# Exponents of the mixer's decays from one product of 32 rows over a table in memory

## Chip, cores and metric

One core of one Trainium2 chip runs the whole program. The metric is the device time of one execution in microseconds; the median of three runs of the kernel before is 1855.97 us.

## What is computed

A hybrid block over 2 sequences of 2048 tokens with 256 channels: a state-space mixer, a mixture of eight experts (two for each token), an attention over heads, and the experts again, each added to its input. The change is in the mixer. Its core, cut to what matters:

```python
dt = softplus(dt + dt_bias);  A = -exp(A_log)             # 8 heads of 64 channels, state of 128
def step(h, inp):
    dA_t, dtx_t, B_t, C_t = inp                           # dA = exp(dt * A)
    h = h * dA_t[:, :, None, None] + dtx_t[..., None] * B_t[:, None, None, :]
    y = jnp.einsum('bhpn,bn->bhp', h, C_t)
    return (h, y)
y = ssd_scan(dt, A, x, Bm, Cm) + D * x
y = rms_norm(y * silu(z)) * norm_w;  out = y @ W_out.T
```

The kernel computes the recurrence in chunks of 128 tokens. Within a chunk the weight of token j in the output of token i is exp(cum_i - cum_j + log dt_j), where cum is the running sum of dt * A, times the product of C_i and B_j, for each of the 8 heads, and zero for j after i.

## The kernel before

The mixer runs over 16 chunks c of 128 tokens; each chunk has two halves b (the two sequences), numbered q = 2c + b. Every engine has its own program `mixer(c, n)`, which works on chunk c and prepares chunk n = c + 1; the order within each engine is written out by hand, and engines meet through semaphores (`M["..."]`). Chunks 0 to 3 and 15 are written out; 4 to 14 run in a loop. From chunk 3 on the engines also split the raw expert weights into two rounded parts (L1540, L1782, L938, L947) and normalise finished rows (L1521).

TensorE's order in a chunk is: projections of chunk n (`xbc`, L244 to L246, 36 products of 256 columns), the output product of the half before (`mix_out`), `decay(c, 1)` (L1904, L1907), `z(c, 0)`, `x_back(c, 0)` (transposes, L1888, L1889), B times C (L1896), `from_state` (L1915), `x_back(c, 1)`, `increment` (L1921), `within` (L1929), `z(c, 1)`, the same three for the second half, a transposition of normalised rows (L1960), `y_back(c, 0)` (L1941), `decay(n, 0)`, `mix_out(c, 0)`, `y_back(c, 1)`.

`decay` fills two PSUM banks (BK[3], BK[4]), four heads in each, with the exponents. For each bank there is one bf16 product that writes the mask, and then one f32 product per head of 128 columns, whose stationary operand is one column of dt * A (ANOW) spread over 128 columns and whose moving operand is the triangular matrix. ScalarE's `decays` (L1470) takes the exponential of each head in an instruction of its own, with cum_j and log dt_j as a bias of each partition (PNC). GpSimd copies the 16 columns of dt * A of a chunk into ANOW (L1755).

ScalarE's order is `pre(n)` (L1455, L1459: bias, scale and copy of the projections out of PSUM), `xs(c, 0)` (L1504, L1505), `zs` (L1496), `xs(c, 1)`, `decays(c, 1)`, the square of the half before (L1484), the rounding of raw weights, `zs(c, 1)`, normalised rows (L1521), `yt(c, 0)` (L1478), `decays(n, 0)`, the copies of outputs (L1489), `yt(c, 1)`, and `xc(n)` (L1510, SiLU). VectorE runs the 18 taps of the convolution (L1111) in pieces between the mask (L1126), `from_state` (L1135), `increment` (L1151), `within` (L1144), `outputs` (L1157, L1160) and `rest` (L1166). GpSimd runs `inputs` (L1772, L1775) and `state` (L1765). The sync engine's queue (SP) loads and stores rows and raw weights in a round of its own per chunk (L957 to L976).

Ahead of the mixer, dt * A (PA), its running sums and the biases (PNC) are computed for all chunks at once; a barrier of all engines follows.

Of the kernel before, what the change touches and what calls it, by code (L numbers as in the profile page):

```python
# [12 lines left out]
P = 128  # L13
NC = L // P
# [34 lines left out]
def hybrid_block(nc: bass.Bass, u, w_in, conv_w, conv_b, dt_bias, a_log, d_skip, norm_w, w_mix_out,  # L49
# [8 lines left out]
    with ctx:  # L58
# [91 lines left out]
        dve_step, act_step, pool_step, pe_step = sem("dve_step"), sem("act_step"), sem("pool_step"), sem("pe_step")  # L150
# [4 lines left out]
        zeroed = sem("zeroed")  # L155

# [3 lines left out]
        w_split = nc.dram_tensor("w_split", [E, EW // HF, P, HF], f32, kind="Internal").ap()  # L160
        in_parts = lambda ap: ap.rearrange("p (j n) -> p j n", n=HF)
# [37 lines left out]
        ANOW = take(2 * H).rearrange("p (b h) -> p b h", b=2)  # L199
# [12 lines left out]
        LOGITS0 = X[:, 2 * D + 4 * HALF:2 * D + 4 * HALF + NQ * E]  # L212
        UNITS = E + E // 2
# [132 lines left out]
        def norm_pe(pe, N, dest):  # L346
# [33 lines left out]
            "act_in", "act_out", "cum", "a_now", "xts", "xbc", "taken", "tapped", "xc", "z", "zs", "rg", "bc",  # L380
# [206 lines left out]
        def route_pe(pe, f):  # L587
# [49 lines left out]
            "w0", "w1", "w2", "w3", "w4", "w_part", "w_hi", "w_lo", "xh", "tr", "xt", "xd", "xth", "split", "kd", "vd", "q0", "q1",  # L637
# [269 lines left out]
        def _(sp):  # L907
# [7 lines left out]
            for dst, src in ((DTB, dt_bias), (ALG, a_log), (DSK, d_skip), (ROUTE_B[:, 0:E], b_route),  # L915
# [3 lines left out]
                         w_route.rearrange("(k p) n -> p k n", p=P)).then_inc(loaded_small, 16)  # L919
            barrier(sp)  # L920
# [65 lines left out]
            for s in range(3):  # L986
# [5 lines left out]
                         w_v_rows.rearrange("(k p) n -> p k n", p=P)).then_inc(A["w4"], 16)  # L992
# [42 lines left out]
        def _(dve):  # L1035
# [216 lines left out]
            st(dve.memset(LN4, 1.0))  # L1252
            mixer(None, 0)
# [175 lines left out]
        def _(act):  # L1429
# [35 lines left out]
            def decays(c, b):  # L1465
# [76 lines left out]
            def mixer(c, n):  # L1542
# [30 lines left out]
                st.clear()  # L1573
            mixer(None, 0)
# [18 lines left out]
            def round_weights(j):  # L1593
                act.wait_ge(A[f"w{j}"], 16)
# [138 lines left out]
        def _(pool):  # L1733
            st = Steps(pool, pool_step)
            st(pool.memset(DX, 0.0))
            DXZ = DX.rearrange("p b n -> p (b n)")
            st.after()
# [3 lines left out]
            st.clear()  # L1741
# [10 lines left out]
            def prepare(n):  # L1752

                need(pool, M["rg"], 2 * n)
# [448 lines left out]
```

## Time and profile before

| | |
|---|---|
| median of 3 runs | 1855.97 us (1854.76 to 1856.77) |
| profiled execution | 1857.58 us, its span 1855.8 us |
| TensorE, VectorE, ScalarE, GpSimd busy | 87%, 71%, 43%, 40% of the span |
| mean granted clock of TensorE | 0.948 |
| mixer | from 86.8 us (barrier) to about 557 us |

The mixer is about a quarter of the span. Times in the trace are microseconds from the span's start. Busy spans on TensorE overlap, as its products are pipelined: the distance from one start to the next tells what one costs. In a timeline, consecutive instructions of one line are merged (x8 is eight of them), and the brackets give the idle time ahead of them and what ended it. The queue of an engine is named with a q (SPq). "MATMUL ... 128x128 f32 x8" at L1907 stands for four products of the program, each recorded as two.

### The profile page before, as it was taken

The page shows a single profiled execution, that of the slowest core. Times are in us where ns is not written, and L with a number is a line of the kernel's source. Part 1 is how long each engine was busy: PE and PEld are TensorE (multiplying, and loading weights), DVE is VectorE, ACT ScalarE, POOL GpSimd, SP SyncE. Part 2 cuts the span into 40 slices and gives each one's busy share as a digit, 9 for nine tenths or more (in the row PEclk, how much of TensorE's full clock was granted, in tenths as well). Part 3 has the DMA queues.
Part 4 walks back from the last instruction along what each step waited for, and adds up shares of the span by engine and source line. Part 5 has one row for each costly group of instructions (what it writes and reads, how often), then busy time and mean ns, then how long its engine had stood idle before and what let it go on. Part 6 is the DMA issues. An engine that isn't in the chain of part 4 may idle for free. (4 is left out here: it accounts for less than half of the span.)

```text
span 1855.8 us, 35792 instructions
## 1 busy us (share of the span) xinstructions
PE 1611.6 (87%) x9680; PEld 1365.9 (74%) x9681; DVE 1323.7 (71%) x3042; ACT 795.0 (43%) x1648; POOL 738.8 (40%) x845
## 2 busy tenths in 40 slices
PE   3799999999873899999995799999994899989997
PEld 3778778778753677777774588888883677777776
DVE  6368888888858567667664577777768666667665
ACT  2478888888840222222231344444430222222221
POOL 2222544544510455555574222112110455555554
PEclk9999999999975899999998899999995899999999
DMA  4000333443445445453533203100002155453532
GB/s 150 29 1 23 124 133 132 154 139 130 153 142 207 132 114 119 103 129 72 139 67 61 97 24 108 39 28 23 23 29 105 36 118 114 91 137 74 127 78 41
DMA packets 119554, 173.60 MB, mean 94 GB/s; under 512 B 20912, under 2 KB 74416, under 8 KB 119120
## 3 DMA queue, kind: packets, MB, share of 16 engines
q1 hardware_dynamic: 92096, 134.76, 22.1%
q0 software_dynamic: 27408, 38.22, 12.6%
q8 instruction: 25, 0.41, 0.1%
q14 instruction: 25, 0.20, 0.0%
HBM read 111.73 MB, written 61.21 MB: 93 GB/s over the span
## 5 line engine op out<-in xcount | busy, mean ns | idle before, releaser
L765 ACT ACTIVATE HIDDEN_HI<-BK 128x512 fp32r<-128x512 f32 x142 | 85.0, 598 | 554.8 <-PE BK L732 554.8
L719 PE MATMUL BK<-RING,TOKENS_HI 128*128 x568 | 242.3, 427 | 2.3 <-SPq L557 2.3
L722 PE MATMUL BK<-RING,TOKENS_HI 128*128 x568 | 230.3, 405 | 4.0 <-issue 4.0
L725 PE MATMUL BK<-RING,TOKENS_LO 128*128 x568 | 227.7, 401 | 0.0
L244 PE MATMUL BK<-RING,HIDDEN_HI 128*128 x568 | 169.6, 299 | 3.5 <-DVE HIDDEN_LO L845 3.1
L685 POOL COPY IDC<-IDX 128x1 int32 (+1 forms) x142 | 103.2, 727 | 150.1 <-DVEq L147 130.1
L245 PE MATMUL BK<-RING,HIDDEN_HI 128*128 x568 | 161.3, 284 | 0.0
L687 POOL DMA_INDIRECT KEEP<-xn_dram,IDC x142 | 144.7, 1019 | 41.0 <-POOL IDC L685 41.0
L246 PE MATMUL BK<-RING,HIDDEN_LO 128*128 x568 | 159.3, 280 | 0.0
L1111 DVE SCALAR_TENSOR_TENSOR PHASE<-PHASE 128x256 f32<-128x256 f32 x288 | 124.7, 495 | 28.7 <-ACT PHASE L1459 28.7
L1822 POOL TENSOR_TENSOR KEEP<-KEEP,PHASE 128x512 f32<-128x512 f32 x32 | 40.0, 1251 | 246.3 <-PE BK L2059 245.0
L244 PEld LDWEIGHTS BK<-RING,HIDDEN_HI 128*128 128x128 f32 x568 | 108.7, 191 | 38.6 <-issue 36.4
L722 PEld LDWEIGHTS BK<-RING,TOKENS_HI 128*128 128x128 f32 x568 | 108.6, 191 | 27.6 <-issue 12.4
L698 POOL DMA_INDIRECT out<-KEEP,IDC x71 | 114.0, 1605 | 36.7 <-POOL IDC L696 32.9
L698 POOL DMA_INDIRECT acc_dram<-KEEP,IDC x71 | 113.4, 1597 | 32.5 <-POOL IDC L696 30.5
L725 PEld LDWEIGHTS BK<-RING,TOKENS_LO 128*128 128x128 f32 x568 | 108.6, 191 | 21.1
L719 PEld LDWEIGHTS BK<-RING,TOKENS_HI 128*128 128x128 f32 x568 | 108.3, 191 | 20.2 <-issue 2.5
L696 POOL COPY IDC<-IDX 128x1 int32 (+1 forms) x142 | 26.0, 183 | 242.9 <-DVE KEEP L801 203.1
L1772 POOL TENSOR_TENSOR PHASE<-PHASE 128x512 f32<-128x512 f32 x32 | 34.1, 1067 | 221.1 <-ACT PHASE L1505 221.1
L788 DVE TENSOR_TENSOR KEEP<-BK,X 128x512 f32<-128x512 f32 x142 | 97.4, 686 | 32.4 <-PE BK L725 31.8
L777 DVE COPY GATE<-KEEP 128x1 f32 x142 | 21.8, 154 | 133.0 <-PE BK L725 133.0
L793 DVE SCALAR_TENSOR_TENSOR KEEP<-KEEP,GATE 128x512 f32<-128x512 f32 x142 | 106.7, 752 | 12.9
(306 smaller groups left out, 4827.3 us busy)
## 6 DMA issues: line engine op xcount, KB each, us to landing
RING<-w_split SPq DMA_DIRECT2D x96, 512.0 KB, 4.3
X<-in_w SPq DMA_DIRECT2D x24, 512.0 KB, 3.6
w_split<-SPLIT_HI SPq DMA_DIRECT2D x24, 512.0 KB, 3.5
w_split<-SPLIT_LO SPq DMA_DIRECT2D x24, 512.0 KB, 4.3
X<-in_b SPq DMA_DIRECT2D x2, 4096.0 KB, 15.7
X<-in_u SPq DMA_DIRECT2D x2, 2048.0 KB, 12.4
X<-in_u SPq DMA_DIRECT2D x16, 256.0 KB, 2.9
acc_dram<-KEEP SPq DMA_DIRECT2D x16, 256.0 KB, 3.2
```

What stands on the lines that cost most here:

```text
L244: pe.matmul(out, hi, w_hi, start=start, stop=False)
L245: pe.matmul(out, hi, w_lo, start=False, stop=False)
L246: return pe.matmul(out, lo, w_hi, start=False, stop=stop)
L685: st(eng.tensor_copy(IDC[:, p:p + 1], IDX[:, ds(t, 1)]))
L687: eng.indirect_dma_start(out=XG[:, p, :], out_offset=None, in_=xn_dram, in_offset=bass.IndirectOffsetOnAxis(ap=IDC[:, p:p + 1], axis=0)).t ...
L698: eng.indirect_dma_start(out=acc, out_offset=bass.IndirectOffsetOnAxis(ap=IDC[:, 2 + p:3 + p], axis=0), in_=YO[:, p, :], in_offset=None, c ...
L719: eng.matmul(out, XFH[:, p, x], hi, start=k == 0, stop=False)
L722: eng.matmul(out, XFH[:, p, x], lo, start=False, stop=False)
L725: i = eng.matmul(out, XFL[:, p, x], hi, start=False, stop=k == KD - 1)
L788: eng.tensor_tensor(HB[:, p], BK[2 * p + 1][:, :], B1[:, ds(e, 1), HF:2 * HF], ALU.add).then_inc(r["hb"], 1)
L793: eng.scalar_tensor_tensor(HB[:, p], HB[:, p], GATE[:, p:p + 1], HA[:, p], ALU.mult, ALU.mult).then_inc(r["gated"], 1)
L1111: ins = dve.scalar_tensor_tensor(ACC[:, m], XB[:, m, :, s:s + P], CW[:, m, s:s + 1], ACC[:, m], ALU.mult, ALU.add)
```

## The change

The running sums are kept as rows in a table in memory. Ahead of the barrier the sync queue zeroes the table `cum_rows`, and TensorE computes, besides the sums that it had, the running sums with (half, head) on partitions and the transposed biases, all in BK[4]. After the barrier ScalarE rounds these to ROWHI and VectorE takes the remainder ROWLO; the sync queue stores both. A row of the table is 9 x 128 long, so that a read of eight rows at a stride shorter by one block gives a block-diagonal tile of 8 rows by 8 x 128 columns. For each half it loads the tile of the high part, of the low part (DMOVE), and the rows of biases, high and low (DSTAY). The rest of DSTAY is ones, and the rest of DMOVE a block-diagonal of ones. One product of 32 rows and 512 columns then gives cum_i - cum_j + log dt_j for four heads.

In `decay`, the four f32 products per bank become that one product. In `decays`, eight exponentials with a bias become two of 128x512 without. ANOW and GpSimd's copy go. The sync queue gets two waits on `rg` and eight transfers at the head of each round. The semaphore `w4` of the attention's weights is merged with `w3`, and a step counter that TensorE's expert phase did not use goes.

```diff
+        decay_here = [sem(f"decay_here{b}") for b in range(2)]
+        HB_ = (H + 1) * P
+        cum_rows = nc.dram_tensor("cum_rows", [2, (NQ + 1) * H, HB_], f32, kind="Internal").ap()
+        start_rows = nc.dram_tensor("start_rows", [2, NQ * H, P], f32, kind="Internal").ap()
...
+            sp.wait_ge(zero_ready, 1)
+            whole = cum_rows.rearrange("s r n -> (s r n)").rearrange("(p n) -> p n", p=P)
+            zeros, cols = DX.rearrange("p b n -> p (b n)"), whole.shape[1]
+            for at in range(0, cols, 2 * DI):
+                w = min(2 * DI, cols - at)
+                sp.dma_start(whole[:, at:at + w], zeros[:, 0:w]).then_inc(table, 16)
+            sp.wait_ge(table, 16 * -(-cols // (2 * DI)))
+            sp.dma_start(cum_rows[0, NQ * H:, 0:P], CST[0:H, C_ONE:C_ONE + P]).then_inc(table, 16)
             barrier(sp)
...
+            def rows_of(s, q):
+                flat = cum_rows[s].rearrange("r n -> (r n)").rearrange("(q n) -> q n", n=H * HB_)
+                return flat[q, 0:H * H * P].rearrange("(h n) -> h n", h=H)
+
+            def store_rows_of_decay():
+                sp.wait_ge(M["rows"], 3)
+                for s, rows in enumerate((ROWHI, ROWLO)):
+                    sp.dma_start(cum_rows[s, 0:NQ * H, 0:P].rearrange("(m p) n -> p m n", p=P),
+                                 rows[:, 0:2 * P].bitcast(f32).rearrange("p (m n) -> p m n", m=2)).then_inc(table, 16)
+                    sp.dma_start(start_rows[s].rearrange("(m p) n -> p m n", p=P),
+                                 rows[:, 2 * P:].bitcast(f32).rearrange("p (m n) -> p m n", m=2)).then_inc(table, 16)
+                sp.wait_ge(table, 16 * 10)
+                for b in range(2):
+                    for s in range(2):
+                        sp.dma_start(DMOVE[(2 + s) * H:(3 + s) * H, b].bitcast(f32), rows_of(0, NQ)).then_inc(decay_here[b], 16)
+
+            def load_decay(q):
+                b = q % 2
+                for s in range(2):
+                    sp.dma_start(DMOVE[s * H:(s + 1) * H, b].bitcast(f32), rows_of(s, q)).then_inc(decay_here[b], 16)
+                    sp.dma_start(DSTAY[(2 + s) * H:(3 + s) * H, b].bitcast(f32), start_rows[s, H * q:H * q + H, :]
+                                 ).then_inc(decay_here[b], 16)
...
+            store_rows_of_decay()
+            for q in range(2):
+                load_decay(q)
             load_sum(0)
...
             for c in range(NC + 3):
                 n = c - 3
+                if c + 1 < NC:
+                    for b in range(2):
+                        sp.wait_ge(M["rg"], 2 * c + b + 1)
+                        load_decay(2 * c + 2 + b)
...
             st(dve.memset(LN4, 1.0))
+            dve.tensor_copy(DSTAY[0:4 * H], CST[0:4 * H, C_ONE:C_ONE + P].unsqueeze(1).broadcast_to([4 * H, 2, P])
+                            ).then_inc(M["rows"], 1)
+            dve.wait_ge(M["rows"], 2)
+            dve.tensor_tensor(ROWLO, BK[4][:, :], ROWHI.bitcast(f32), ALU.subtract).then_inc(M["rows"], 1)
...
-                for h in range(H):
-                    i = act.activation(LM[:, b, h], BK[3 + h // 4][:, (h % 4) * P:(h % 4 + 1) * P], ACT.Exp,
-                                       bias=PNC[:, ds(q * 8 + h, 1)])
+                for g in range(2):
+                    i = act.activation(LM[:, b, 4 * g:4 * g + 4], BK[3 + g][:, :].rearrange("p (h i) -> p h i", h=4), ACT.Exp)
...
+            act.wait_ge(M["cum"], 2)
+            act.activation(ROWHI, BK[4][:, :], ACT.Copy).then_inc(M["rows"], 1)
             mixer(None, 0)
...
-                act.wait_ge(A[f"w{j}"], 16)
+                act.wait_ge(A[f"w{j}"], 32 if j == 3 else 16)
...
-                need(pool, M["rg"], 2 * n)
-                pool.tensor_copy(ANOW.rearrange("p b h -> p (b h)"), PA[:, ds(16 * n, 16)]).then_inc(M["a_now"], 1)
...
+            for m in range(2):
+                pe.matmul(BK[4][:, m * P:(m + 1) * P], PA[:, m * P:(m + 1) * P], CST[:, C_UP:C_UP + P], start=True, stop=True)
+            pe.wait_ge(M["act_in"], 3)
+            for m in range(2):
+                i = pe.transpose(BK[4][:, (2 + m) * P:(3 + m) * P], PNC[:, m * P:(m + 1) * P], ident)
+            i.then_inc(M["cum"], 1)
             barrier(pe)
...
-                pe.wait_ge(M["a_now"], c + 1)
+                pe.wait_ge(decay_here[b], 64 * c + 96)
...
-                    for h in range(4):
-                        i = pe.matmul(BK[3 + g][:, h * P:(h + 1) * P], ANOW[:, b, 4 * g + h:4 * g + h + 1].broadcast_to([P, P]),
-                                      CST[:, C_UP:C_UP + P], start=False, stop=h == 3)
+                    i = pe.matmul(BK[3 + g][:, :], DSTAY[0:4 * H, b], DMOVE[0:4 * H, b, g * 4 * P:(g + 1) * 4 * P],
+                                  start=False, stop=True)
```

## Rows read from the trace of the kernel before

**Rows 1.** Table by stage, one steady chunk: busy us of each engine, granted clock, DMA share, GB/s.

```profile
278.75:306.62 27.87, 26.32 (x185) 22.45 (x184) 24.29 (x54) 24.26 (x53) 13.85 (x14) 1.00 0.42 141
```

**Rows 2.** Waits, 130 to 500 us: waiter, releaser, us in total, times, longest.

```profile
DVE PHASE L1151 <- POOL PHASE L1765: 18.2, 14, 1.3
...
DVE MIX_YT_LO L1166 <- ACT MIX_YT_HI L1478: 6.0, 11, 0.6
```

**Rows 3.** Timeline of VectorE (start, us, engine, line, operation, idle before and releaser).

```profile
295.03 1.68 DVE L1111 SCALAR_TENSOR_TENSOR PHASE<-PHASE 128x256 f32<-128x256 f32 x4 [0.60 <-ACT PHASE L1459]
...
299.75 0.69 DVE L1151 TENSOR_TENSOR PHASE<-PHASE,BK 128x512 f32<-128x512 f32 x1 [1.31 <-POOL PHASE L1765]
...
308.18 0.69 DVE L1166 TENSOR_TENSOR MIX_YT_LO<-BK,MIX_YT_HI 128x512 fp32r<-128x512 f32 x1 [0.54 <-ACT MIX_YT_HI L1478]
```

**Rows 4.** Timeline of ScalarE, the same chunk.

```profile
288.81 1.49 ACT L1510 ACTIVATE PHASE<-PHASE 128x1536 f32<-128x1536 f32 x1 [1.33 <-DVE PHASE L1111]
...
294.35 0.65 ACT L1459 ACTIVATE PHASE<-BK 128x512 f32<-128x512 f32 x1
295.57 0.28 ACT L1504 ACTIVATE PHASE<-BK 128x128 f32<-128x128 f32 x1 [0.57 <-PE BK L1889]
295.74 0.59 ACT L1505 ACTIVATE PHASE<-BK 128x512 f32<-128x512 f32 x1
296.22 0.61 ACT L1496 ACTIVATE PHASE<-BK 128x512 f32<-128x512 f32 x1
...
299.56 2.18 ACT L1470 ACTIVATE W<-BK,PHASE 128x128 f32<-128x128 f32 x8
...
307.55 0.60 ACT L1478 ACTIVATE MIX_YT_HI<-BK 128x512 fp32r<-128x512 f32 x1
```

**Rows 5.** Timeline of TensorE, the same chunk.

```profile
291.04 0.39 PE L1904 MATMUL BK<-CST 128*128 128x512 bf16 x1
291.27 1.05 PE L1907 MATMUL BK<-CST,PHASE 128*128 128x128 f32 x8
...
293.18 0.48 PE L244 MATMUL BK<-MIX_IN_HI,MIX_XTS_HI 128*128 128x512 f32 x1
293.50 0.40 PE L245 MATMUL BK<-MIX_IN_LO,MIX_XTS_HI 128*128 128x512 f32 x1
293.74 0.39 PE L246 MATMUL BK<-MIX_IN_HI,MIX_XTS_LO 128*128 128x512 f32 x1
...
294.67 0.60 PE L1888 MATMUL BK<-CST,PHASE 128*128 128x128 f32 x4
...
307.15 0.38 PE L1904 MATMUL BK<-CST 128*128 128x512 bf16 x1
```

**Rows 6.** Timeline of GpSimd, the same chunk.

```profile
296.60 1.04 POOL L1772 TENSOR_TENSOR PHASE<-PHASE 128x512 f32<-128x512 f32 x1 [12.73 <-ACT PHASE L1505]
...
298.60 1.04 POOL L1765 TENSOR_TENSOR PHASE<-PHASE 128x512 f32<-128x512 f32 x1
```

**Rows 7.** Timeline of the sync engine's queue, the same chunk.

```profile
300.70 0.35 SPq L938 DMA_DIRECT2D X<-in_w  x1
308.84 0.36 SPq L947 DMA_DIRECT2D w_split<-SPLIT_HI  x1
```

**Rows 8.** Timelines after the first barrier: sync queue, TensorE, ScalarE.

```profile
86.83 0.38 SPq L924 DMA_DIRECT2D X<-in_u  x1
...
92.94 0.39 PE L1904 MATMUL BK<-CST 128*128 128x512 bf16 x1
...
101.93 1.49 ACT L1510 ACTIVATE PHASE<-PHASE 128x1536 f32<-128x1536 f32 x1 [3.08 <-DVE PHASE L1111]
```

**Rows 9.** DMA issues by tile: count, KB each, median us to landing.

```profile
PHASE<-in_dt_bias SPq DMA_DIRECT2D x1, 4.0 KB, 3.1
...
X<-in_w SPq DMA_DIRECT2D x2, 512.0 KB, 3.6
```

**Rows 10.** Timeline of TensorE at the start of the last chunk.

```profile
512.25 0.58 PE L244 MATMUL BK<-MIX_OUT_HI,MIX_YT_HI 128*128 128x256 f32 x1 [4.24 <-DVE MIX_YT_LO L1166]
```

More of the change, by code:

```diff
@@ L148, in barrier @@
             eng.wait_ge(bar, 5 * n)
[L150 removed]
+        dve_step, act_step, pool_step = sem("dve_step"), sem("act_step"), sem("pool_step")
         loaded_small, loaded_b = sem("loaded_small"), sem("loaded_b")
@@ L155, in hybrid_block @@
         zeroed = sem("zeroed")
+        zero_ready, table = sem("zero_ready"), sem("table")
+        decay_here = [sem(f"decay_here{b}") for b in range(2)]
         xn_dram = nc.dram_tensor("xn_dram", [NTOK + P, XW], f32, kind="Internal").ap()
@@ L198, in hybrid_block @@
         SS = take(NQ)
-        ANOW = take(2 * H).rearrange("p (b h) -> p b h", b=2)
         MB = CST[:, C_MASK:C_MASK + P].bitcast(bf16)
@@ L212, in hybrid_block @@
         LOGITS0 = X[:, 2 * D + 4 * HALF:2 * D + 4 * HALF + NQ * E]
+        at_x = 2 * D + 4 * HALF + NQ * E
+        ROWHI, ROWLO = (rounded(n, "X", at_x + i * 4 * P, 4 * P) for i, n in enumerate(("ROW_HI", "ROW_LO")))
+        DMOVE = rounded("DECAY_MOVING", "X", at_x + 8 * P, 2 * H * P).rearrange("p (b n) -> p b n", b=2)
+        DSTAY = rounded("DECAY_STATIONARY", "X", at_x + 8 * P + 2 * H * P, 2 * P).rearrange("p (b n) -> p b n", b=2)
+        assert at_x + 8 * P + 2 * H * P + 2 * P <= NQ * D
         UNITS = E + E // 2
@@ L379, in hybrid_block @@
         M = {n: sem("mix_" + n) for n in (
-            "act_in", "act_out", "cum", "a_now", "xts", "xbc", "taken", "tapped", "xc", "z", "zs", "rg", "bc",
+            "act_in", "act_out", "cum", "rows", "xts", "xbc", "taken", "tapped", "xc", "z", "zs", "rg", "bc",
             "decay", "masked", "y2", "st", "y1", "y2_read", "y1_read", "st_read", "y", "scaled", "ytr", "yth", "yt", "po", "po_out",
@@ L636, in hybrid_block @@
         A = {n: sem("att_" + n) for n in (
-            "w0", "w1", "w2", "w3", "w4", "w_part", "w_hi", "w_lo", "xh", "tr", "xt", "xd", "xth", "split", "kd", "vd", "q0", "q1",
+            "w0", "w1", "w2", "w3", "w_part", "w_hi", "w_lo", "xh", "tr", "xt", "xd", "xth", "split", "kd", "vd", "q0", "q1",
             "kds", "vds", "prod", "sin", "sexp", "spr", "out0", "out1", "otr", "oth", "ot", "po", "x3",
@@ L991, in _ @@
             sp.dma_start(WVR.rearrange("p (k n) -> p k n", k=KA),
-                         w_v_rows.rearrange("(k p) n -> p k n", p=P)).then_inc(A["w4"], 16)
+                         w_v_rows.rearrange("(k p) n -> p k n", p=P)).then_inc(A["w3"], 16)
             for s, src in enumerate((ln_w, ln_b)):
@@ L1734, in _ @@
             st = Steps(pool, pool_step)
-            st(pool.memset(DX, 0.0))
+            pool.memset(DX, 0.0).then_inc(zero_ready, 1)
             DXZ = DX.rearrange("p b n -> p (b n)")
-            st.after()
+            pool.wait_ge(zero_ready, 1)
             for dst in (xn_dram, acc_dram, out):
@@ L2022, in _ @@
             barrier(pe)
-            st = Steps(pe, pe_step)
-            experts("pe", pe, st, 0, acc_dram)
+            experts("pe", pe, None, 0, acc_dram)
             barrier(pe)
@@ L2064, in combine @@
                 pe.wait_ge(A["w3"], 16)
-                pe.wait_ge(A["w4"], 16)
+                pe.wait_ge(A["w3"], 32)
                 for m in range(KD):
@@ L2148, in _ @@
             barrier(pe)
-            experts("pe", pe, st, 1, out)
+            experts("pe", pe, None, 1, out)
             barrier(pe)
```

1 line of the change is left out of this document (removed).

## The prediction

> **What bounds the kernel now.** I read four things in this order: the table by stage, to see whether one engine fills the mixer's chunks; the waits, to see whose idle time recurs; the timelines of VectorE, ScalarE, TensorE and GpSimd over one chunk, to follow each wait to its source; and the sync queue, for room for new transfers. One chunk of the steady loop lasts 27.87 us. TensorE is busy for 26.32 us of it, VectorE and ScalarE for 24.3 us each, at a granted clock of 1.00 [rows 1]. TensorE looks like the bound, but its spans overlap (a 512-column product takes 0.40 us and the next one starts 0.24 us later, [rows 5]), so its busy time overstates its work. The waits show what closes the loop. VectorE's taps end and release ScalarE's SiLU at 288.81 [rows 4]; ScalarE then runs without a gap to the last copy of the next chunk's projections, 294.35 + 0.65 = 295.00 [rows 4]; VectorE's next chunk starts at 295.03 [rows 3], and 27.87 us later the same again. In that loop VectorE stands idle twice: 1.3 us ahead of L1151, for GpSimd's scaled state, and 0.54 us ahead of L1166, for ScalarE's copy of the transposed output [rows 2, 3]. These two waits, and not TensorE's work as such, are what this change can take out.
>
> **The first wait, followed back.** L1151 at 299.75 waits for GpSimd's third operation (298.60 + 1.04); GpSimd had been idle until 296.60, when ScalarE's copy of x was there [rows 6]. ScalarE was itself idle for 0.57 us until TensorE had transposed x (L1889) [rows 4]; that transposition starts at 294.67 [rows 5]. Ahead of it in TensorE's program stand decay(c, 1), from 291.04, and z(c, 0), from 293.18 [rows 5].
>
> *TensorE's part.* Decay(c, 1) takes 293.18 - 291.04 = 2.14 us. It has two groups, each with one masked bf16 product (the next instruction starts 0.23 us later) and four f32 products, shown as eight [rows 5]. In the new form each group is the mask and one product of 512 columns. No row shows a product of 32 rows. The nearest is the 512-column product of rounded operands with 128 rows, at 293.74 - 293.50 = 0.24 us [rows 5]. Bounds: nothing gained if it ran like the four that it replaces (1.07 us per group less 0.23 = 0.84 us), and 0.24 us above; I take 0.24, because operand kind and column count are the same. New decay: 2 x (0.23 + 0.24) = 0.94, say 1.0 us; saved 1.15 us per call. The Trainium skill (TensorE: Matmul & The Clock Gate, Back-to-back issue gap) makes the gap depend on the columns alone, N / 2.4 + 2.5 ns, so 32 rows would cost what 128 do, an estimated 0.22 us from that formula; by it the sum moves by 0.04 us a call.
>
> TensorE's 1.15 us are only worth what ScalarE can use. ScalarE is not free for x before 295.0, so exactly its 0.57 us of idle time go. GpSimd moves by 0.57, its third result by 0.57, and L1151's wait falls from 1.31 to 0.74 us. What is late next there is ScalarE's own run to 295.0, which is untouched.
>
> **The second wait.** L1166 at 308.18 waits for the copy at 307.55, the end of a run of ScalarE without gaps from the second copy of x on [rows 3, 4]. In that run lie the eight exponentials of decays(c, 1), 2.18 us [rows 4]. New: two of 128x512 from PSUM. The nearest price is the start of the copy L1505 to the start of L1496, 296.22 - 295.74 = 0.48 us [rows 4]; bounds 0.48 and 0.61, taken 0.52, so 1.05 us, saved 1.1 us. With the second copy of x some 0.2 us earlier too, ScalarE arrives about 1.3 us earlier, VectorE 0.57 us earlier: the wait of 0.54 us goes. What is late next is TensorE's transposition of y, which now starts at once after within(c, 1) and ends about 1.1 us earlier than before; it just keeps pace. Saved per chunk: 0.57 + 0.54 = 1.11 us. The other call, decays(n, 0), saves as much on TensorE and ScalarE and gives nothing: ScalarE waits 1.33 us for VectorE's taps behind it [rows 4].
>
> **What is costed at nothing.** GpSimd's copy of the exponents goes; the two casts behind it have until the next chunk's z, so nothing follows. The zeroing of the table (five transfers), the ones row and SyncE's wait stand ahead of the first barrier, in which SyncE had nothing to issue until 86.83 [rows 8]. The two sums and two transposes that TensorE gains stand beside ScalarE's last exponentials ahead of the barrier. The merged semaphore in the attention's weight load only makes ScalarE wait for a load issued far earlier. If one of these covers were missing, it would cost about 1 us once.
>
> **SyncE in the steady loop.** Load_decay(2c+2) and (2c+3) are eight transfers at the head of SyncE's round, behind the raw weights' load at 300.70 and ahead of store_split at 308.84 [rows 7]. An issue costs 0.35 to 0.38 us [rows 7, 8], so 3 us in all, in a hole of 7.8 us. The two new waits (on decay(c, 1) of 291.04 and on the call half a chunk ahead of it) are over by then; behind them stand the stores of split weights. The rows needed by decay(n, 0) leave from 301.1 to 302.5, behind 512 KB of raw weights (3.6 us to landing); a 4 KB load landed in 3.1 us [rows 9]; so they are there by 304.5 to 306. The product wants them at 307.15 - 1.1 = 306.0 [rows 5]. That is close, but TensorE can be 0.7 us late there for nothing: its decay would end at 307.0, and the transposed output that it takes next is ready at 308.18 + 0.69 - 1.11 = 307.76 [rows 3]. Costed at 0.
>
> **Start-up, which the change makes longer.** The barrier opens at 86.8 and the first decay started at 92.94 [rows 8]. New chain: ScalarE's rounding 0.6, VectorE's remainder 0.7, four stores of together 512 KB issued in 1.5 us, the last landing in 3.6 us (the nearest row is a 512 KB load, [rows 9]), then eight loads issued in 2.7 us and 3.1 us for the last: 88.2, 89.7, 93.3, 96.0, 99.1. The first decay is thus 6 us late. Behind it stand on TensorE the projections of chunk 1 and on ScalarE the SiLU of chunk 0, which was only due at 101.93 because it waits for taps [rows 8]. TensorE will have stood for 6 us and will run its first products at half rate, as after 4.24 us of idle time in the last chunk (a 256-column product of 0.58 us, [rows 10]). Its decay then takes 1.9 us in place of 2.14, the exponentials 1.05 in place of 2.18, so they end 6.2 - 0.2 - 1.1 = 4.9 us later; ScalarE had 3.08 us of idle time ahead of the SiLU [rows 8], which is then 1.8 us late. I take +2 us; bounds 0 (rows there by 95) and +6 (all of the delay passed on). The Trainium skill (DMA: Bandwidth & Descriptors, Anatomy of one DMA) gives each transfer a fixed cost of about 2 us; by that the two hops would be an estimated 4 us in place of 3.6 + 3.1 = 6.7, and the SiLU on time.
>
> **Last chunk.** There VectorE has no taps left and follows TensorE, which restarts slowly after an idle 4.24 us [rows 10]; a shorter decay is worth between 1.15 us in full and 2.3 us at half rate. I take 1.7 us.
>
> **Sum.** Chunks 3 to 14: 12 x 1.11 = 13.3. Chunks 1 and 2, where the wait ahead of L1166 is absent: 2 x 0.57 = 1.1. Last chunk 1.7. Start-up -2.0. Together 14.1 us. The profiled execution, 1857.58 us with a span of 1855.8, would become 1843.5; the median of the runs shown is 1.6 us below it, so 1855.97 - 14.1 = 1841.9. I say 1842.
>
> **Rivals.**
> (a) *Only the first wait goes.* ScalarE's second rounding of raw weights stands in the run ahead of 307.55 and would move up to about 304.8, and its load, issued at 300.70, lands 3.6 us later [rows 7, 9]: 0.5 us of room. If that, or rows that land past 308, holds ScalarE or TensorE, the second 0.54 us stays: 14 x 0.57 + 1.7 - 2 = 7.7 us, 1848.3. Chance 0.15.
> (b) *More is gained.* ScalarE and GpSimd being earlier, VectorE's operations meet less of GpSimd's memory traffic, up to 0.4 us a chunk, and the start-up is free: 14.1 + 4.8 + 2 = 21 us, 1835. Chance 0.12.
> (c) *It does not do what it says on TensorE:* the product of 32 rows is decomposed like the f32 ones. Then TensorE gains nothing and only the exponentials' 0.54 us are left: 12 x 0.54 + 0.6 - 2 = 5 us, 1851. Against it: operands are written as rounded values, like those of the projections. Chance 0.05.
> (d) *Slower: TensorE's clock falls in each chunk.* It has 1.15 us less to do twice a chunk. Today a chunk has at most 27.87 - 26.32 = 1.55 us of idle time at a granted 1.00 [rows 1]; if all of it met with 1.15 us ahead of y_back(c, 1), TensorE would stand for 2.7 us, and the fall is seen after 4.24 us [rows 10]. If 2.7 us were enough (the point from which it decides), the 36 projections behind it, 0.12 us each by half of the 0.24 us of 512 columns [rows 5], would take 4.3 us longer and x would come 4.3 - 1.15 = 3.1 us later than now, less the 0.57 us that ScalarE has to spare: +2.5 us a chunk, 12 x 2.5 = 30 us, 1886. Chance 0.04. The same page on the clock gate says that an idle array drops to 1.2 GHz; this is the place where it would bite.
> (e) *Slower or level through the rows:* if SyncE's loads land over 9 us after issue, each chunk loses what it gained and more; beyond that point 1 us costs 1 us. The 3.1 us of a small load speak against it [rows 9]. At 1 us beyond: 1857 to 1861. Chance 0.07, half of it within 0.2%.
>
> **How the numbers follow.** Forecast 0.57, with its own range 1838 to 1847. The measurement tells 0.2%, 3.7 us, from no change: faster is below 1852.3. Forecast, (a), (b) and most of (c) are faster: about 0.86; I leave 0.07 for level and 0.07 for slower. The range reaches from (b) to the near end of (c): 1834 to 1852; outside lie (d), (e) and the ends.
>
> **What would show it.** After: steady period 26.7 to 26.9 us; the wait ahead of L1151 near 0.75 us and that ahead of L1166 gone; ScalarE's wait for L1889 gone; the product with 32 rows 0.24 us after the mask's; no wait of TensorE for decay_here in the loop; first decay near 99. The forecast is wrong if the period is still 27.8, if TensorE's clock in the chunks is below 1.00, or if TensorE waits for rows in each chunk.

## The result, and the profile after

The changed kernel takes 1850.7 us (median of 20 runs), the kernel before 1855.3 us on the same chip: ratio 0.9976, 95% interval 0.9967 to 0.9984. It is faster, by a third of what was forecast: 4.6 us in place of 14.1. In the two profiled executions the spans are 1855.8 and 1849.5 us. 2.6 us of these 6.3 lie in the mixer, whose last product starts at 556.63 us before and at 554.05 after. The rest lies behind it, in code that the change leaves as it is. That part takes 1291 to 1300 us in the executions profiled below, without order, so nothing is read from it.

One steady chunk in the table by stage, which answers to [rows 1] (length, then busy us of TensorE, its weight loads, VectorE, ScalarE, GpSimd, then clock, DMA share, GB/s):

```profile
278.75:306.34 27.59, 25.31 (x157) 19.37 (x156) 25.52 (x54) 22.35 (x41) 14.54 (x13) 1.00 0.43 148
```

The period fell by 0.28 us, from 27.87 to 27.59, where 1.11 was forecast. TensorE and ScalarE have 1.0 and 1.9 us less to do. VectorE, which lost no instruction, is busy for 1.2 us more, and GpSimd for 0.7 us more though it lost its copy. The waits from 130 to 500 us say that what was to go did go; the row for L1166 (now L1213) is not there any more, and this one answers to the first of [rows 2] (L1151 is now L1198):

```profile
DVE PHASE L1198 <- POOL PHASE L1814: 3.0, 11, 0.3
```

15.2 us less of the one wait and 6.0 us of the other, and only 2.6 us of mixer. The timeline of VectorE over the same chunk (as [rows 3]; L1158 are the taps, L1173 the mask, L1204 and L1207 the outputs) shows what took their place:

```profile
296.70 2.46 DVE L1158 SCALAR_TENSOR_TENSOR PHASE<-PHASE 128x256 f32<-128x256 f32 x4 [0.59 <-ACT PHASE L1510]
299.09 1.21 DVE L1173 TENSOR_TENSOR W<-W,BK 128x1024 f32<-128x1024 f32 x1
...
301.17 0.69 DVE L1198 TENSOR_TENSOR PHASE<-PHASE,BK 128x512 f32<-128x512 f32 x1 [0.27 <-POOL PHASE L1814]
...
309.18 0.68 DVE L1213 TENSOR_TENSOR MIX_YT_LO<-BK,MIX_YT_HI 128x512 fp32r<-128x512 f32 x1
309.78 1.19 DVE L1204 TENSOR_TENSOR PHASE<-PHASE 128x512 f32<-128x512 f32 x1
311.07 1.59 DVE L1207 TENSOR_TENSOR PHASE<-PHASE 128x512 f32<-128x512 f32 x1
312.58 5.45 DVE L1158 SCALAR_TENSOR_TENSOR PHASE<-PHASE 128x256 f32<-128x256 f32 x11
```

For the second half of the chunk the kernel before has:

```profile
308.79 1.81 DVE L1157 TENSOR_TENSOR PHASE<-PHASE 128x512 f32<-128x512 f32 x1
310.71 1.58 DVE L1160 TENSOR_TENSOR PHASE<-PHASE 128x512 f32<-128x512 f32 x1
312.21 4.43 DVE L1111 SCALAR_TENSOR_TENSOR PHASE<-PHASE 128x256 f32<-128x256 f32 x11
```

The first four taps take 2.46 us in place of 1.68 [rows 3], the last eleven 5.45 in place of 4.43. Counted from start to start, the account of the chunk is (us, after less before): first taps +0.80, the stretch with the wait ahead of L1198 -1.05, outputs of the first half +0.18, the stretch with the wait ahead of L1213 -0.60, outputs of the second half, where L1204 fell from 1.81 to 1.19, -0.62, last taps +1.00. The sum is -0.29, the 0.28 of the period. One of the four taps, with what GpSimd does beside it (two timelines, the same stretch):

```profile
297.89 1.27 DVE L1158 SCALAR_TENSOR_TENSOR PHASE<-PHASE 128x256 f32<-128x256 f32 x1
```

```profile
297.63 1.25 POOL L1821 TENSOR_TENSOR PHASE<-PHASE 128x512 f32<-128x512 f32 x1 [11.44 <-ACT PHASE L1555]
298.84 1.22 POOL L1824 TENSOR_TENSOR PHASE<-PHASE 128x512 f32<-128x512 f32 x1
300.03 1.03 POOL L1814 TENSOR_TENSOR PHASE<-PHASE 128x512 f32<-128x512 f32 x1
```

A tap takes 0.48 us alone. This one is issued 0.26 us into GpSimd's operation and ends after it; GpSimd's own operation is longer too, 1.25 us where the one of [rows 6] took 1.04. In the kernel before, GpSimd began 1.57 us after VectorE's chunk start, as the last of the four taps ended and the mask began (1.59 us after it), which reads PSUM. Now it begins 0.93 us after it, among the taps. GpSimd now begins 0.64 us earlier within the chunk than before; this earlier arrival, which was meant to save time, is what made them meet.

In ScalarE's and TensorE's timelines the forecast steps are there, with one size off (as [rows 4, 5]; L1554 is the copy of x, L1521 the exponentials, L1959 the mask, L1961 the product of 32 rows):

```profile
296.02 0.65 ACT L1510 ACTIVATE PHASE<-BK 128x512 f32<-128x512 f32 x1
296.60 0.28 ACT L1554 ACTIVATE PHASE<-BK 128x128 f32<-128x128 f32 x1
...
300.96 1.09 ACT L1521 ACTIVATE W<-BK 128x512 f32<-128x512 f32 x2
```

```profile
292.71 0.39 PE L1959 MATMUL BK<-CST 128*128 128x512 bf16 x1
293.02 0.49 PE L1961 MATMUL BK<-DECAY_MOVING,DECAY_STATIONARY 32*128 32x512 f32 x1
293.45 0.39 PE L1959 MATMUL BK<-CST 128*128 128x512 bf16 x1
293.77 0.50 PE L1961 MATMUL BK<-DECAY_MOVING,DECAY_STATIONARY 32*128 32x512 f32 x1
294.20 0.50 PE L253 MATMUL BK<-MIX_IN_HI,MIX_XTS_HI 128*128 128x512 f32 x1
```

ScalarE's idle 0.57 us is gone and the exponentials take 1.09 us. A call of `decay` takes 294.20 - 292.71 = 1.49 us, not 1.0: 0.31 us from mask to product, 0.43 us from product to what follows.

Chunks 1 and 2, where no raw weights are split yet, lost time, and so did chunk 3 (28.26 us in place of 27.72). The same stretch of VectorE's timeline in chunk 2, before:

```profile
158.67 1.68 DVE L1111 SCALAR_TENSOR_TENSOR PHASE<-PHASE 128x256 f32<-128x256 f32 x4 [1.33 <-ACT PHASE L1459]
...
163.35 0.69 DVE L1151 TENSOR_TENSOR PHASE<-PHASE,BK 128x512 f32<-128x512 f32 x1 [1.27 <-POOL PHASE L1765]
...
183.67 1.68 DVE L1111 SCALAR_TENSOR_TENSOR PHASE<-PHASE 128x256 f32<-128x256 f32 x4 [1.00 <-ACT PHASE L1459]
```

and after:

```profile
159.88 3.24 DVE L1158 SCALAR_TENSOR_TENSOR PHASE<-PHASE 128x256 f32<-128x256 f32 x4 [1.33 <-ACT PHASE L1510]
...
164.78 0.67 DVE L1198 TENSOR_TENSOR PHASE<-PHASE,BK 128x512 f32<-128x512 f32 x1
```

The wait of 1.27 us is gone, and the four taps cost 1.56 us more; the chunk takes 185.65 - 159.88 = 25.77 us in place of 25.00. VectorE's chunk starts, before and after, give the whole account: 107.80 and 108.37 (chunk 0, start-up +0.57), 133.67 and 134.13, 158.67 and 159.88, 183.67 and 185.65, 211.39 and 213.91 (chunk 4, 2.52 behind by now), then 0.28 us back per chunk, to 490.00 and 489.72 (chunk 14). TensorE starts the last chunk at 512.25 and 511.69 and ends it 2.6 us earlier, so the last chunk gains 2.0 us.

At the start, the sync queue and TensorE (as [rows 8]):

```profile
88.65 0.39 SPq L960 DMA_DIRECT2D cum_rows<-ROW_HI  x1
...
92.08 1.29 SPq L967 DMA_DIRECT2D DECAY_MOVING<-cum_rows  x4
```

```profile
96.22 0.39 PE L1959 MATMUL BK<-CST 128*128 128x512 bf16 x1 [2.54 <-DMA DECAY_STATIONARY<-start_rows]
```

The first decay starts at 96.22, 3.3 us later than before, not 6. The last store is issued at 90.13 and the stores are done by 92.08; the last row that the first half needs is issued at 94.44.

### The profile page after: what moved, and what is told of

Same layout as the page of the kernel before. It is cut to its first block and busy times, and to the rows that moved or that the text cites. A ratio compares the mean times of both kernels' runs of the same rounds, so it can differ in the third digit from the quotient of the medians.

```text
span 1849.5 us, 34669 instructions
## 1 busy us (share of the span) xinstructions
PE 1594.1 (86%) x9238; PEld 1315.9 (71%) x9239; DVE 1345.1 (73%) x3044; ACT 763.6 (41%) x1457; POOL 745.2 (40%) x829
## 5 line engine op out<-in xcount | busy, mean ns | idle before, releaser
L1158 DVE SCALAR_TENSOR_TENSOR PHASE<-PHASE 128x256 f32<-128x256 f32 x288 | 149.7, 583 | 27.6 <-ACT PHASE L1510 27.6
```

What stands on the lines that cost most here:

```text
L1158: ins = dve.scalar_tensor_tensor(ACC[:, m], XB[:, m, :, s:s + P], CW[:, m, s:s + 1], ACC[:, m], ALU.mult, ALU.add)
```

## The experiments

The theory, T1: VectorE's operations with two operands in SBUF and GpSimd's operations take turns, a whole instruction at a time, so that a wait taken out comes back as longer instructions wherever the new timing makes them meet. The Trainium skill (SBUF — State Buffer, Who interferes with whom) states this as a rule: the pair of ports that the two share is a lock held for the whole instruction, and a VectorE instruction with two inputs in SBUF contends with a GpSimd instruction that reads SBUF. The rows above agree: a tap of 0.48 us took 1.27, while L1173 and L1182, with an operand in PSUM, kept 1.21 and 0.68 us everywhere. That GpSimd's operation beside it lengthens as well, 1.04 to 1.25 us, fits a lock that it waits for in turn. The one that is issued first keeps its time: in the kernel with both moves, below, VectorE's output of 300.26 takes 0.68 us and GpSimd's operation of 300.31 takes 1.54. The rivals are T2, the new transfers of rows slow VectorE, and T3, something else sets the period and the longer instructions only fill idle time.

**Take GpSimd's subtractions out, in both kernels.** These are the largest operations that VectorE meets, four of 128x512 per chunk. The same edit in the kernel before is e12. Both leave out the low parts of the split expert weights (the high parts are stored in their place).

```diff
-                for i in range(2):
-                    x = slice(i * 512, (i + 1) * 512)
-                    ins = pool.tensor_tensor(RAWLO[:, h, x], RAW[:, h, x], RAWHI[:, h, x].bitcast(f32), ALU.subtract)
+                ins = pool.tensor_tensor(GATE[:, h:h + 1], CST[:, 0:1], CST[:, 0:1], ALU.subtract)
...
-                    for w, to in ((RAWHI, at), (RAWLO, at + lo)):
+                    for w, to in ((RAWHI, at), (RAWHI, at + lo)):
```

> The changed kernel; GpSimd's subtractions for the low parts of the expert weights are left out (the high parts are stored twice), so four operations of 1.39 us per chunk are gone from GpSimd in chunks 3 to 14. Theory 1 (VectorE's operations with two operands in SBUF and GpSimd's operations take turns as whole instructions; the waits that the change removed came back as such turns): the eleven taps fall from 5.46 to 4.43 us, the products ahead of them (1.19 and 1.58 us) to 0.68 each, the first four taps stay at 2.46; the period falls from 27.59 by up to 2.4 us to 25.2 to 26, the time by 18 to 29 us to 1822 to 1833. Theory 2 (the new row transfers slow VectorE): taps stay at 5.46 us, time stays near 1850.7. Theory 3 (something else sets the period, collisions only fill slack): taps are fast, the period stays at 27.6, time 1850.

> The kernel before the change, with GpSimd's subtractions for the low parts of the expert weights left out in the same way as in e2_no_low_parts (the high parts are stored twice). Compared with that run (1822.4 us) it tells what the change is worth where GpSimd's splitting cannot be met. Theory 1 (turns between VectorE and GpSimd gave the gain back): VectorE's two products of 1.81 and 1.58 us fall to 0.68, the period from 27.87 to about 25.8, and the change's own worth is 0.6 to 0.8 us a chunk, this run at 1829 to 1834. Theory 3 (something else sets the period): the difference stays at 0.28 us a chunk as with the splitting, this run at 1825 to 1828.

Measured: changed kernel without the subtractions 1822.4 us, ratio to the kernel before 0.9816 (0.9796 to 0.9837), period 25.15 us; kernel before without them 1839.9 us, 0.9920 (0.9898 to 0.9941), period 26.75 us. So with them out of the way the same change is worth 1839.9 - 1822.4 = 17.5 us, 1.6 us a chunk, and the mixer's last product starts 15.4 us earlier (542.03 to 526.64). The two ran on different chips; by the ratios, each taken beside the kernel before on its own chip, the difference is 1.0%, an estimated 19 us. Both expectations missed in part: the first taps are back at 1.67 us in the changed kernel, and the change is worth more than twice the 0.6 to 0.8 us a chunk that was expected. VectorE in the changed kernel without subtractions:

```profile
286.44 1.67 DVE L1158 SCALAR_TENSOR_TENSOR PHASE<-PHASE 128x256 f32<-128x256 f32 x4 [0.69 <-ACT PHASE L1510]
...
291.12 0.69 DVE L1198 TENSOR_TENSOR PHASE<-PHASE,BK 128x512 f32<-128x512 f32 x1 [1.27 <-POOL PHASE L1814]
...
298.80 0.68 DVE L1213 TENSOR_TENSOR MIX_YT_LO<-BK,MIX_YT_HI 128x512 fp32r<-128x512 f32 x1
299.40 0.68 DVE L1204 TENSOR_TENSOR PHASE<-PHASE 128x512 f32<-128x512 f32 x1
300.18 0.69 DVE L1207 TENSOR_TENSOR PHASE<-PHASE 128x512 f32<-128x512 f32 x1
```

The outputs of the second half take 0.68 and 0.69 us, and the eleven taps 4.44 us. In this arrangement GpSimd starts 1.40 us after VectorE (0.93 in the changed kernel), and the wait ahead of L1198 is back at 1.27 us, yet the kernel is far faster: the period is 2.44 us shorter, by 1.74 us on the outputs and 1.00 on the last taps, of which the first stretch takes some 0.3 back. T3 falls: with the cause of most of VectorE's longer instructions taken away, the changed kernel is 28 us faster. This run also takes work away; the kernel with one operation moved, below, does not. Where the 1.6 us come from in this pair: the wait for L1459 ahead of the first taps 1.27 to 0.69 (without the change ScalarE hardly waits for VectorE's taps ahead of the SiLU, so its own run, with the eight exponentials in it, makes the SiLU late), that ahead of L1151 1.52 to 1.27, that ahead of L1166 0.54 to 0, and small parts.

**Load the rows once.** The exponents of chunk 0 serve all chunks; the eight transfers per chunk go.

```diff
-                        load_decay(2 * c + 2 + b)
...
-                pe.wait_ge(decay_here[b], 64 * c + 96)
+                pe.wait_ge(decay_here[b], 96)
```

> The changed kernel; the rows of the table are loaded for the first two halves only and used for all (the exponents of chunk 0 throughout), so the loop has none of the eight new transfers per chunk. Theory 1: taps stay at 2.46 and 5.46 us, period 27.6, time within 2 us of 1850.7. Theory 2 (the transfers slow VectorE): taps return to 1.68 and 4.43 us, period 25.8, time near 1830. Theory 3: no change.

Measured: 1850.65 us, 0.9976 (0.9962 to 0.9990), period 27.58 us, first taps 2.46 and last 5.45 us as in the changed kernel. The transfers cost nothing; T2 falls.

**Each half of the change alone.** TensorE's call of `decay` made as long as before, 2.13 us, by three more masks (they add large negative numbers to entries that are masked already); then eight exponentials in place of two.

```diff
+                    for _ in range(2 - g):
+                        pe.matmul(BK[3 + g][:, :].rearrange("p (h i) -> p h i", h=4), identb,
+                                  maskb.unsqueeze(1).broadcast_to([P, 4, P]), start=False, stop=False)
```

> The changed kernel, with three more mask products in each decay (they add the mask again, which changes nothing below the diagonal but its size), so that TensorE's decay lasts about 2.15 us as before the change, while ScalarE keeps its short exponentials. It undoes TensorE's part alone. Theory 1: x comes back 0.57 us later, GpSimd starts later and the first four taps finish ahead of it: 1.68 us in place of 2.46; VectorE's wait for GpSimd's scaled state returns to 1.1 to 1.3 us; the two nearly cancel, period 27.4 to 27.9, time 1849 to 1854. Theory 2: the first taps stay at 2.46 us and the wait returns, period 28.4, time 1860. Theory 3: as theory 2 for the time, TensorE's work sets it.

```diff
-                for g in range(2):
-                    i = act.activation(LM[:, b, 4 * g:4 * g + 4], BK[3 + g][:, :].rearrange("p (h i) -> p h i", h=4), ACT.Exp)
+                for h in range(H):
+                    i = act.activation(LM[:, b, h], BK[3 + h // 4][:, (h % 4) * P:(h % 4 + 1) * P], ACT.Exp)
```

> The changed kernel with eight exponentials of 128x128 per half in place of two of 128x512. It undoes ScalarE's part alone. Theory 1: ScalarE's run to the transposed output is 1.1 us longer again, the wait ahead of the subtraction for it comes back with 0.3 to 0.6 us, but GpSimd's splitting does not move, so fewer of the last taps collide: period 27.6 to 27.9, time 1850 to 1856. Theory 2: no effect on taps, the wait adds in full: 1856. Theory 3: no change.

Measured: with the longer decay 1849.3 us, 0.9965 (0.9951 to 0.9978), period 27.51; with eight exponentials 1852.4 us, 0.9977 (0.9965 to 0.9989), period 27.57. Both stand within 2 us of the changed kernel. With the longer decay the meeting of [rows 3, 6] is as it was before the change:

```profile
292.36 1.68 DVE L1158 SCALAR_TENSOR_TENSOR PHASE<-PHASE 128x256 f32<-128x256 f32 x4 [0.59 <-ACT PHASE L1510]
...
297.08 0.69 DVE L1198 TENSOR_TENSOR PHASE<-PHASE,BK 128x512 f32<-128x512 f32 x1 [1.32 <-POOL PHASE L1814]
...
306.64 1.59 DVE L1207 TENSOR_TENSOR PHASE<-PHASE 128x512 f32<-128x512 f32 x1
308.15 5.46 DVE L1158 SCALAR_TENSOR_TENSOR PHASE<-PHASE 128x256 f32<-128x256 f32 x11
```

So TensorE's saved time, the whole of the first 0.57 us, bought nothing: first taps of 1.68 and a wait of 1.32 us make the stretch to L1198 0.25 us longer than 2.46 and 0.27 do, and the outputs of the first half, 2.06 us in place of 2.40, give that back. With eight exponentials the wait ahead of L1213 stays away (307.41 directly follows 306.81 + 0.67); that it would come back was expected and missed. ScalarE's rows tell why:

```profile
299.20 1.47 ACT L1521 ACTIVATE W<-BK 128x128 f32<-128x128 f32 x8
...
306.52 0.60 ACT L1528 ACTIVATE MIX_YT_HI<-BK 128x512 fp32r<-128x512 f32 x1
```

Without a bias the eight take 1.47 us and not the 2.18 of [rows 4], so this run takes back only 0.38 of the 1.09 us that ScalarE saves, and its copy is there at 307.12. What ScalarE's whole saving is worth here was not run.

**Place GpSimd's work otherwise.** Three kernels: its two copies in `prepare` moved to ScalarE, ahead of `xc`; one of its four subtractions moved ahead of the second half's state update, where VectorE runs the mask from PSUM (`split_low` gets the pieces to do as an argument); and both. Nothing is left out.

```diff
-                if n is not None:
-                    prepare(n)
...
+            def casts(n):
+                need(act, M["z"], 2 * n)
+                for dst, src in ((XTSHI, XHI), (XTSLO, XLO)):
+                    i = act.activation(dst, src[:, ds(2 * n, 2), :].bitcast(f32).rearrange("p b (k t) -> p k b t", k=KD), ACT.Copy)
+                i.then_inc(M["xts"], 1)
```

> The changed kernel with GpSimd's two casts of the input (1.07 us each) moved to ScalarE, ahead of its SiLU, where it now waits 2.7 us for the taps. Theory 1: GpSimd's splitting starts up to 2.1 us earlier and meets two fewer of VectorE's long products or taps; the eleven taps return to 4.43 us, the sum of VectorE's four products may grow by part of that; period 26.3 to 27.1, time 1836 to 1846. A variant of theory 1, in which every operation of GpSimd costs VectorE its length wherever it stands, gives the same, since two operations are gone. Theory 3: 1850.

```diff
                         inputs(c, b)
+                        if b and (not isinstance(c, int) or 0 <= c - 3 < UNITS):
+                            split_low(c, 0, (0,))
                         state(c, b)
...
-                    for h in range(2):
-                        split_low(c, h)
+                    split_low(c, 0, (1,))
+                    split_low(c, 1)
```

> The changed kernel with the first of GpSimd's four splitting operations moved ahead of its scaling of the second half's state, into the 1.6 us in which it waits there, beside VectorE's mask of the second half, which has an operand in PSUM. Nothing is taken away, one operation only moves. Theory 1 (only operations with two operands in SBUF take turns with GpSimd): the splitting ends 1.2 to 1.4 us earlier, the first of the eleven taps is 1.0 us shorter (4.43 us in all), period 26.5 to 26.9, time 1839 to 1844. The variant in which every operation of GpSimd costs VectorE its length wherever it stands: period unchanged, 27.6, time 1850. Theory 3: unchanged too.

> Both moves together: the two casts on ScalarE and one splitting operation early. Theory 1: period 25.6 to 26.4, time 1829 to 1838; what could be late next is ScalarE's rounding of the second raw half, which the splitting then waits for. Theory 3: 1850.

Measured: 1841.5 us, 0.9936 (0.9913 to 0.9960); 1840.7 us, 0.9921 (0.9896 to 0.9946); both 1837.6 us, 0.9921 (0.9891 to 0.9951), period 26.00. The second removes no work at all: GpSimd and VectorE issue the same instructions as in the changed kernel, one of them at another place, and the time is 10 us lower than the changed kernel's. So it is not the amount of GpSimd's work that costs VectorE, but where it stands. The eleven taps are back at 4.43 us.

The profiled chunks of the first two are of more than one length. With the one operation moved (table by stage, two neighbouring chunks):

```profile
267.25:293.99 26.74, 25.02 (x154) 19.38 (x154) 24.65 (x54) 22.35 (x41) 14.22 (x12) 1.00 0.44 153
293.99:321.73 27.74, 26.27 (x154) 20.80 (x154) 24.66 (x53) 22.54 (x40) 14.22 (x12) 0.94 0.45 150
```

At a granted clock of 1.00 a chunk takes 26.7 to 27.0 us; five of the ten steady ones have 0.94 and take 27.7 to 28.0. The mean is 27.3, only 0.27 us less than in the changed kernel, in an execution of 1845.9 us, the longest of four. The kernel with the copies moved has 26.75 at 1.00 and two chunks of 29.04 us at 0.88. So VectorE's and GpSimd's meeting is worth 0.8 us a chunk as long as TensorE keeps its clock, and some executions give part of it back. VectorE's second half with both moves:

```profile
304.82 1.75 DVE L1204 TENSOR_TENSOR PHASE<-PHASE 128x512 f32<-128x512 f32 x1
306.67 0.69 DVE L1207 TENSOR_TENSOR PHASE<-PHASE 128x512 f32<-128x512 f32 x1
```

**The change, with GpSimd placed otherwise.** The kernel before with the same two moves, and the kernel with both once more, on one chip.

> The kernel before, with the two moves of e14_early_and_casts: one of GpSimd's four subtractions a chunk placed ahead of the state update, and the two copies of prepare on ScalarE. It asks what the change is worth once GpSimd's work is laid out otherwise: e14 stands at a ratio of 0.9921 to the kernel before. T1 (turns between VectorE and GpSimd): the two moves help the kernel before as well, but its two waits (1.31 and 0.54 us a chunk) stay, so the period falls from 27.87 to between 26.4 and 27.2 and the time to about 1838 to 1847; e14 is then ahead of it by 0.2 to 0.5%, which is the change's worth in that layout. If the moves alone give all of e14's gain: period 26.0 and 1838, and the change is worth nothing there. T3 (another chain sets the period): the moves do nothing here, 27.8 and 1854.

> The same kernel as e14_early_and_casts, in more rounds, to narrow its ratio beside the kernel before with the same two moves. T1: ratio 0.990 to 0.994 to the kernel before, period 26.0 us.

Measured: kernel before with the moves 1849.3 us, 0.9971 (0.9957 to 0.9985), period 27.40; changed kernel with them 1838.1 us, 0.9909 (0.9880 to 0.9938). There the change is worth 11.2 us (by the two intervals an estimated 5 to 17), against 4.6 as it was made, though the moves alone give the kernel before only 5.4 us. Its time and period were expected lower, at 1838 to 1847 and 26.4 to 27.2: its chunk waits 1.28 us for ScalarE ahead of the first taps, where the changed kernel with the moves waits 0.60. The profiled execution of the second run was a surprise: it went through two arrangements of the same program.

```profile
355.81 1.67 DVE L1158 SCALAR_TENSOR_TENSOR PHASE<-PHASE 128x256 f32<-128x256 f32 x4 [3.57 <-ACT PHASE L1510]
...
381.75 2.46 DVE L1158 SCALAR_TENSOR_TENSOR PHASE<-PHASE 128x256 f32<-128x256 f32 x4 [0.60 <-ACT PHASE L1510]
```

From 270.26 to 297.81 the period was 27.55 us, with 1.67 us for the first taps and a wait of 1.27 ahead of L1198. After a longer wait, 3.57 us, the chunk at 355.81 took 25.94 and the next 26.01 us, with first taps of 2.46 us, and it stayed so. The ten executions of this kernel lie between 1831.9 and 1849.9 us, the twenty of the changed kernel between 1847.7 and 1856.7. In both arrangements the granted clock is 1.00; the chunk between them is where it falls:

```profile
297.81:325.32 27.51, 24.73 (x155) 19.15 (x154) 24.27 (x53) 23.56 (x42) 12.40 (x10) 1.00 0.43 148
325.32:355.81 30.49, 27.71 (x155) 22.26 (x154) 24.37 (x54) 23.78 (x42) 12.40 (x10) 0.89 0.47 160
381.75:407.76 26.01, 25.03 (x154) 19.37 (x154) 23.91 (x54) 23.38 (x43) 12.69 (x10) 1.00 0.47 157
```

Between 341.0 and 347.7 TensorE's products of 256 columns start 0.21 us apart in place of 0.12, at the clock's lower level (1.2 in place of 2.4 GHz). In the 7 us before it had stood idle for 1.04, 0.87 and 0.29 us; the chunk before has the same three waits and no fall. The projections were late by that and VectorE waited 3.57 us for them; from there on it and GpSimd meet in the other arrangement. That this delay is what turned it was not tried, and why the clock fell in this chunk and not in the one before, no run shows.

**The product over 128 rows.** Does the shape of 32 rows make the decay long? The moving table gets 96 rows of zeros and the stationary one 96 rows of ones; the second kernel adds both moves.

```diff
-                    i = pe.matmul(BK[3 + g][:, :], DSTAY[0:4 * H, b], DMOVE[0:4 * H, b, g * 4 * P:(g + 1) * 4 * P],
+                    i = pe.matmul(BK[3 + g][:, :], DSTAY[:, b], DMOVE[:, b, g * 4 * P:(g + 1) * 4 * P],
```

> The changed kernel with the decays' product over 128 rows instead of 32, the 96 added rows zero in the moving table: same result, same columns. If the shape of 32 rows is what makes the product cost 0.43 us up to the next instruction and the mask ahead of it 0.31, the two go to about 0.22 to 0.25 and a call of decay from 1.49 to about 1.0 us. If they stay at 0.31 and 0.43, the rows are not the reason, and the cost lies with the switch from the mask's bf16 to the product's type. T1 in either case: time within 0.2% of the changed kernel (ratio 0.996 to 0.999), since TensorE's saved half microsecond moves the decays earlier by too little to leave the turns.

> The changed kernel with both moves of e14_early_and_casts and the product over 128 rows of e10_rows_128. e14 was seen in two arrangements, with a period of 26.00 us and with one of 27.54 us, the second one in the profile of e14_again up to 330 us and the first behind it. T1: the decays are 0.56 us shorter each (0.93 in place of 1.49 us), which shifts VectorE's operations against GpSimd's once more; where the turns fall decides, so the time lies between 1832 and 1850 as e14's, with a period of 26.0 or 27.5. If TensorE's half microseconds were what is missing (T3), the period falls below 25.5 and the time under 1830.

```profile
293.43 0.39 PE L1963 MATMUL BK<-CST 128*128 128x512 bf16 x1
293.47 0.58 PE L1965 MATMUL BK<-DECAY_MOVING,DECAY_STATIONARY 128*128 128x512 f32 x1
293.90 0.39 PE L1963 MATMUL BK<-CST 128*128 128x512 bf16 x1
293.94 0.59 PE L1965 MATMUL BK<-DECAY_MOVING,DECAY_STATIONARY 128*128 128x512 f32 x1
294.36 0.40 PE L253 MATMUL BK<-MIX_IN_HI,MIX_XTS_HI 128*128 128x512 f32 x1
```

A call takes 294.36 - 293.43 = 0.93 us, the 0.94 that the prediction worked out: four times more rows, and 0.56 us less. So the row count is the reason for the 1.49 us. The time is 1852.2 us, 0.9985 (0.9970 to 1.0000), the period 27.57: as with the rest of TensorE's saving, nothing comes of it. With both moves: 1836.2 us, 0.9903 (0.9883 to 0.9923), period 26.01. This is the lowest median of a kernel here that computes everything, with an interval that overlaps that of the moves alone.

## Why the prediction was wrong

It said 1842 us in a range of 1834 to 1852, faster; the result, 1850.7 us, is faster and at the edge of the range. The mechanism named for the gain was there and did not pay.

- **The step that failed: "Saved per chunk: 0.57 + 0.54 = 1.11 us".** It took the removed waits for saved time, which holds only if VectorE's and GpSimd's own durations stay as they are when their timing against each other shifts. Both waits went, and with them 1.05 and 0.60 us of their stretches; 1.80 us came on the two groups of taps, and the outputs gave 0.62 back and took 0.18: 0.28 us were left. Run without GpSimd's subtractions, the same change gave 1.6 us a chunk, and with GpSimd's work placed otherwise 11.2 us in all.
- **It could have been read from the trace before.** The outputs, one shape and one line, took 0.68 us at 121.67 with GpSimd idle and 1.81 us at 308.79 beside its subtractions. GpSimd's first operation [rows 6] began at 296.60, when the four taps of [rows 3] were just over (295.03 + 1.68 = 296.71); moved 0.57 us ahead, it had to meet them. What that costs stood in the same trace: in chunk 0, where GpSimd begins at 108.50, the same four taps take 3.24 us in place of 1.68 (the row below). The prediction had this thought as rival (b), "VectorE's operations meet less of GpSimd's memory traffic, up to 0.4 us a chunk", with the sign turned the wrong way and no look at which operations would meet.

```profile
107.80 3.24 DVE L1111 SCALAR_TENSOR_TENSOR PHASE<-PHASE 128x256 f32<-128x256 f32 x4 [5.90 <-ACT PHASE L1459]
```

- **"New decay: 2 x (0.23 + 0.24) = 0.94, say 1.0 us"** was 1.49, so 0.65 us a call were saved in place of 1.15. The two ends stood in the text and the near one was taken. It cost nothing, as 0.57 us was all that ScalarE could use. The formula of the Trainium skill (TensorE: Matmul & The Clock Gate, Back-to-back issue gap), by which columns alone count, agrees with the products of 128 rows (0.93 us for four, 0.23 each, beside the 0.22 worked out from it) and not with those of 32 among others of 128: there the measurement decides.
- **Chunks 1 and 2, "2 x 0.57"**: they lost 0.75 us each, by the same meeting, with the taps at 3.24 us, and chunk 3, counted with 1.11, lost 0.54.
- **The second wait**: right that it goes and that the exponentials take 1.05 us (1.09). Of the 1.1 us saved there, 0.7 come with the bias that goes, by the run with eight exponentials. That ScalarE's idle time moves to the end of its run was right too: its wait for the taps grew from 1.33 to 2.70 us.
- **Start-up, +2 us**: +0.57. The stores, issued from 88.65, were done by 92.08 and the first rows used at 96.22. The prediction made the first decay wait for all eight loads, and it needs those of its own half alone. The two hops, from the last issue to its use, took 1.95 and 1.78 us, near the estimated 4 us in all that it named beside its 6.7; the section that it cites fits that figure to transfers issued by GpSimd, and these were issued by the sync engine. The range had 0 to 6.
- **Last chunk, 1.7 us**: 2.0. VectorE has no taps there, so nothing is given back.
- **What was costed at nothing** was right: no wait of TensorE for rows in the loop, eight issues of 0.29 to 0.33 us in SyncE's hole, GpSimd's copy, a granted clock of 1.00 in the steady chunk, so no rival (d) in the changed kernel. In the kernels with GpSimd's work moved the clock does fall in some chunks, for 1.0 to 3.0 us each.
- **The sum by what was measured**: -0.57 at start-up, -1.95 over chunks 0 to 3, +3.1 over the eleven from 4 to 14, +2.0 in the last: 2.6 us in the mixer.

## What to carry to other kernels

A wait of VectorE that ends with GpSimd is not time to be had by itself. Before it is counted, list what each of the two runs, with operands in SBUF or PSUM, in the stretch into which the edit moves them, and price each meeting by a row of the same operation alone and together. Where GpSimd has work that is not urgent, place it beside VectorE's PSUM operations first; here one moved instruction was worth some 10 us, the change itself 4.6. Then read the granted clock chunk by chunk: one steady chunk does not stand for all.

## What was not expected of the hardware

- A VectorE operation with both operands in SBUF, issued while one of GpSimd's ran, ended behind it, however short it is alone: a tap of 0.48 us took 1.27 and 1.49, an output of 0.68 us took 1.81. So one short tap can cost about as much as a whole GpSimd operation.
- The same program in one execution ran in two stable arrangements, 27.55 and 26.0 us a chunk, both at a granted clock of 1.00, with one chunk of 0.89 between them. Single executions of this kernel differ by 18 us, where those of the kernel before and of the changed one differ by 9 to 12.
- TensorE's granted clock fell in chunks whose waits are those of chunks in which it did not, and a chunk in which it fell took 1.0 to 3.0 us more.
- A product of 32 rows between products of 128 costs more than one of 128: 1.49 us a call against 0.93 with two of them, 0.28 us each.
